# A recommendation tower on one core: pair products in quarters of the array's columns, padded tables, a tenth table looked up by matmul

## The chip, the cores and the metric

The kernel runs on 1 core of one Trainium2 chip. The metric is the device time of one execution, in microseconds (us); lower is better. Engines: PE (TensorE matmul), PEld (its weight loads), DVE (VectorE), ACT (ScalarE), POOL (GpSimd) and SP (SyncE, which here only issues DMAs).

## What is computed

For each of 2048 samples, 26 table rows of 128 numbers are looked up by id, and with the sample's 128 dense features they make 27 fields. The dot products of all pairs of different fields (351) go, between two copies of the dense features, through three layers. All is fp32.

```python
sd = jnp.einsum('bfd,bd->bf', sparse_values, dense_features)
ss = jnp.einsum('bfd,bgd->bfg', sparse_values, sparse_values)
pairs = ss[:, iu, ju]                                   # iu, ju: upper triangle, k=1
z = jnp.concatenate([dense_features, sd, pairs], axis=1)
...
h = jnp.concatenate([z, r_dense_features], axis=1)      # 607 columns
h = jnp.maximum(h @ W_top1 + b_top1, 0.0)               # 512
h = jnp.maximum(h @ W_top2 + b_top2, 0.0)               # 256
y = h @ W_top3                                          # 1
```

Twelve of the tables have 1000 rows, the others 1250, 12500 or 125000.

## The kernel before

**Tiles, units, steps.** The batch is 16 tiles of 128 samples; two tiles are a unit (256 samples). The order of each engine is written out by hand: after a start-up for unit 0 there are steps s = 1 to 16 of eight slots m each, and every engine's code walks through the same loops. In step s, PE multiplies the pairs of tile s−1, transposes the gathered rows of tile s, selects rows for unit (s+1)//2, and does the seven pieces of the layers for tile s−2 (PIECE_AT). After step 16 come the layers of the last tile.

**Lookup by gather.** The 17 tables outside CHOICE are gathered per tile by POOL: one indirect DMA (line 368) brings 128 rows, one per partition, into a ring `rows` of ROWS_RING = 40 such blocks. From the 41st on, a gather waits until the block it overwrites has been transposed (`lots_turned`, line 367). PE transposes them in lots of up to four (line 578; 17 blocks make lots of 4, 4, 4, 4 and 1) into PSUM tiles `turned`, and ACT copies each lot into `eT` (line 471), which holds the fields with the 128 features on the partitions, samples in 32 groups of four.

**Lookup by matmul.** The 9 tables in CHOICE (1000 rows) lie in SBUF, split in two parts that sum to the fp32 value: `table_hi` (ACT, line 458, rounded) and `table_lo` (DVE, line 395, the remainder). A table is 8 cells of 125 rows. DVE makes one-hot columns for the 256 samples of a unit (line 389) from ids that SP spreads over the partitions (line 260), and PE multiplies each cell's hi and lo parts with them into `chosen_ps` (`select`, lines 565 and 567: 16 matmuls of 256 columns per table and unit). ACT copies the sum into `eT` (line 481), and the dense features beside it (line 489).

**Pair products.** `multiply` (line 582) works on one tile. For each of 32 groups of four samples it runs two matmuls, one per half of the array's columns: two samples' 54 fields as weights, their 52 columns as moving data, so that a 54x52 block holds two samples' products (and crossed ones that nobody reads). The position (0, 0) or (0, 64) in the column direction is given to each. An fp32 matmul is two matmul instructions and two weight loads, so a tile has 128 and 128. They come in four batches of eight groups; two PSUM tiles `product` alternate. Batches 0 and 1 run at slot 0 of the step, 2 and 3 at slot 2. Each batch is copied into `gram` (line 500 on ACT; from tile 13 on line 405 on DVE for the odd ones), SP stores it to a DRAM scratch (line 286) and brings the pairs back as rows (line 295), `pairs`, which the first layer reads (line 618). `multiply` of a tile waits until all its lots, chosen tables and dense features are in `eT`.

**Start-up.** SP loads the 9 tables one after the other, in two DMAs each (lines 270 and 271), into raw rooms inside `eT` and `gram` that nobody needs yet, mixed with spread ids. ACT rounds a table, DVE subtracts and makes one-hots, PE selects; ACT copies chosen tables and transposed lots between. Then `copy_dense`, and step 1 begins.

Of the kernel before, what the change touches and what calls it, by code (L numbers as in the profile page):

```python
# [24 lines left out]
BATCH = 8  # L25
BATCHES = GROUPS // BATCH

PAIR = 2
HALF = P // 2
USED = HALF + PAIR * FIELDS  # L30

CHOICE = [25, 24, 23, 22, 20, 18, 13, 12, 7]
PER_UNIT = [9] * 8
# [3 lines left out]
CP = SELECTED_ROWS // CELLS  # L39
# [21 lines left out]

SLOTS = 8
# [5 lines left out]
ROWS_RING = 40  # L68
# [31 lines left out]
def batches_at(m):  # L100

    return {0: (0, 1), 2: (2, 3)}.get(m, ())
# [54 lines left out]
def dlrm_tower(nc, xT_in, ids_rows, ids_cols, tables, W_top1, b_top1, W_top2, b_top2, W_top3, out):  # L157
    N1, N2 = W_top1.shape[1], W_top2.shape[1]
    assert N1 == L1 * P and N2 == L2 * P and W_top1.shape[0] == 2 * P + PAIRS
    assert all(tables[t].shape[0] == SELECTED_ROWS == CP * CELLS for t in CHOICE)  # L160
# [3 lines left out]
    with ExitStack() as ctx:  # L164
# [6 lines left out]
        def sem(name):  # L171
# [8 lines left out]
        table_lo = sb("table_lo", [P, NS, CELLS, P], F32R)  # L180
        rows = sb("rows", [P, ROWS_RING, P])
        onehot = sb("onehot", [P, PARTS_RING, PART, UNIT], F32R)
        eT = sb("eT", [P, ET_RING, GROUPS, QUAD, FIELDS])
        gram = sb("gram", [P, 2, PAIR, COLS, GROUPS])
# [14 lines left out]
        raws = [flat[:, k * CELLS * P:(k + 1) * CELLS * P] for flat, count in (  # L199
                    (eT[:, 2:4, :, :, :].rearrange("p t q i f -> p (t q i f)"), 6),  # L200
                    (gram[:, :, :, :, :].rearrange("p b i g q -> p (b i g q)"), 3)) for k in range(count)]
        RAWS = len(raws)
# [51 lines left out]
        def _(sp):  # L254
# [9 lines left out]
            def load_table(k):  # L264
                if k >= RAWS:
                    sp.wait_ge(table_hi_ready, k - RAWS + 1)
                    sp.wait_ge(table_lo_ready, k - RAWS + 1)
                raw = raws[k % RAWS]
                flat = tables[CHOICE[k]].rearrange("(p c) d -> p (c d)", p=CP)
                sp.dma_start(raw[0:112, :], flat[0:112, :]).then_inc(raw_in[k], 16)  # L270
                sp.dma_start(raw[112:CP, :], flat[112:CP, :]).then_inc(raw_in[k], 16)
# [7 lines left out]
            def store(T):  # L279
# [4 lines left out]
                for i in range(QUAD if T < TILES - 1 else QUAD // 2):  # L284
                    at = HALF * (i // PAIR) + FIELDS * (i % PAIR)
                    sp.dma_start(cells[i], gram[at:at + FIELDS, T % 2, i % PAIR, :, :])\  # L286
                      .then_inc(gram_stored[T % 2], 16)
# [21 lines left out]
            for k in range(3, NS):  # L309
                load_table(k)  # L310
                if k + 1 < PER_UNIT[0]:
                    load_spread(0, k + 1)
            load_x(1)
            for k in range(3):
# [11 lines left out]
                         allow_slow_non_contiguous=True).then_inc(w_in, 16)  # L326
            load_x(2)
# [47 lines left out]
        def _(dve):  # L375
# [17 lines left out]
            def lower_part(k):  # L393
                dve.wait_ge(table_hi_ready, k + 1)
                nc.vector.tensor_tensor(table_lo[0:CP, k, :, :].rearrange("p c d -> p (c d)"),  # L395
                                        raws[k % RAWS][0:CP, :],
                                        table_hi[0:CP, k, :, :].rearrange("p c d -> p (c d)").bitcast(F32),
                                        ALU.subtract).then_inc(table_lo_ready, 1)

            def copy_products(T, m):  # L400
                at = T * BATCHES + m
                if m < 2 and T >= 2:
# [3 lines left out]
                    gram[0:USED, T % 2, :, :, m * BATCH:(m + 1) * BATCH].rearrange("p i g k -> p k (i g)"),  # L406
                    product[m % 2][0:USED, 0:BATCH * PAIR * COLS].rearrange("p (k c) -> p k c", k=BATCH))\
# [18 lines left out]
            for k in range(NS):  # L426
# [7 lines left out]
            for s in range(1, TILES + 1):  # L434
                if s == 2:
# [19 lines left out]
        def _(act):  # L455
            def upper_part(k):
                act.wait_ge(raw_in[k], 32)
                nc.scalar.copy(table_hi[0:CP, k, :, :].rearrange("p c d -> p (c d)"), raws[k % RAWS][0:CP, :])\
# [34 lines left out]
            def copy_products(T, m):  # L493
                at = T * BATCHES + m
                if T == 0 and m == 0:
                    act.wait_ge(table_lo_ready, NS)
                if m < 2 and T >= 2:
# [3 lines left out]
                    gram[0:USED, T % 2, :, :, m * BATCH:(m + 1) * BATCH].rearrange("p i g k -> p k (i g)"),  # L501
                    product[m % 2][0:USED, 0:BATCH * PAIR * COLS].rearrange("p (k c) -> p k c", k=BATCH))\
                  .then_inc(products_out[1], 1)

            def finish_products():
# [5 lines left out]
                for i in range(QUAD // 2, QUAD):  # L511
                    at = HALF * (i // PAIR) + FIELDS * (i % PAIR)
                    act.dma_start(cells[i], gram[at:at + FIELDS, T % 2, i % PAIR, :, :])\
# [19 lines left out]
            for s in range(1, TILES + 1):  # L533
                for m in range(SLOTS):
# [14 lines left out]
        def _(pe):  # L549
            def select(u, cells):  # L550

                for q in cells:
                    k, c = divmod(q, CELLS)
                    i = FIRST_SPREAD[u] + k
                    at = FIRST_SPREAD[u] * TABLE_PARTS + q // PART
                    if c == 0:
                        if k >= max(PER_UNIT[:u], default=0):
                            pe.wait_ge(table_hi_ready, k + 1)
                            pe.wait_ge(table_lo_ready, k + 1)
# [125 lines left out]
```

## Time and profile before

| | |
|---|---|
| time, median of three runs | 378.99 us (378.97, 378.99, 379.76) |
| the profiled execution | 378.06 us |
| its span, first to last instruction | 376.2 us |
| mean granted TensorE clock | 0.982 of full speed |
| PE / PEld busy | 338.0 us (90%) / 325.8 us (87%) |
| POOL busy | 260.7 us (69%) |
| DVE busy | 225.4 us (60%) |
| ACT busy | 152.3 us (40%) |

Times inside the run count from the span's start. The chain of work that ended last is followed back from the last instruction to what released it each time. "issue" is idle time in which an engine waited for nothing that the profile shows. A matmul's duration includes the pipeline's depth, so many overlap; the pace is read from starts and from whole blocks. The row groups below are in the order of the prediction.

### The profile page before, as it was taken

The numbers are of one execution on the slowest core, as the hardware profiler recorded it, in microseconds if no ns is written. First come the engines' busy times: TensorE is split into PE (matmuls) and PEld (weight loads), VectorE is DVE, ScalarE is ACT, GpSimd is POOL, SyncE is SP. The second block draws the span as 40 slices with busy tenths as digits, with TensorE's granted clock in tenths as the row PEclk, the third lists the DMA queues.
The fourth block names the chain that finished last, engine by engine and source line by source line (L and its number), as shares of the span: only waits on it lengthen the run. The fifth ranks groups of instructions, "written<-read, shape, count | busy, mean of one in ns | idle before, by whom it ended". The sixth has DMA issues, their size and how long they took to land.

```text
span 376.2 us, 10477 instructions
## 1 busy us (share of the span) xinstructions
PE 338.0 (90%) x4312; PEld 325.8 (87%) x4312; DVE 225.4 (60%) x705; ACT 152.3 (40%) x228; POOL 260.7 (69%) x279
## 2 busy tenths in 40 slices
PE   2767699899999999999999999989999999996966
PEld 1655599799999899999999999989988999985956
DVE  1989958465755766664756575564756585731212
ACT  2254465326363534445453626344443524331200
POOL 5777777777777777777777777777777777776000
PEclk9999999999999999999999999999999999998788
DMA  7999797645535555565545454555453452424120
GB/s 182 213 223 233 184 217 134 124 102 108 119 96 118 129 102 118 103 121 122 117 101 114 107 127 92 115 117 117 111 107 101 95 116 82 102 64 98 23 47 1
DMA packets 75924, 44.22 MB, mean 118 GB/s; under 512 B 53298, under 2 KB 69794, under 8 KB 75878
## 3 DMA queue, kind: packets, MB, share of 16 engines
q1 hardware_dynamic: 65528, 25.44, 34.0%
q0 software_dynamic: 8704, 17.84, 19.9%
q8 instruction: 34, 0.56, 0.6%
q10 hardware_dynamic: 1646, 0.29, 0.5%
q14 instruction: 12, 0.10, 0.1%
HBM read 37.78 MB, written 5.76 MB: 116 GB/s over the span
## 4 chain that ended last, share of the span: by engine, by line
PE 61%; DMA 12%; POOL 11%; DVE 6%; issue 5%; SPq 2%; ACT 1%; POOLq 0%; DVEq 0%; ACTq 0%
PE chosen_ps L565 12%; PE chosen_ps L567 12%; POOL rows L368 11%; PE product L596 11%; PE layer_ps L618 10%; PE turned L578 7%; PE layer_ps L624 6%; DMA rows<-in_tbl,ids 5%; DMA eT<-in_tbl 4%; DVE onehot L389 4%; PE layer_ps L613 3%; DMA pairs<-gram_dram 2%; DVE table_lo L395 1%; PE layer_ps L629 1%; SPq L286 1%
## 5 line engine op out<-in xcount | busy, mean ns | idle before, releaser
L368 POOL DMA_INDIRECT rows<-in_tbl,ids x272 | 259.9, 956 | 84.4 <-issue 77.4
L389 DVE TENSOR_SCALAR onehot<-ids_spread,row_of 128x256 fp32r<-128x256 int32 x576 | 180.7, 380 | 15.4 <-PE chosen_ps L567 14.6
L565 PE MATMUL chosen_ps<-onehot,table_hi 125*128 125x256 f32 x576 | 152.9, 301 | 16.1 <-DVE onehot L389 16.1
L567 PE MATMUL chosen_ps<-onehot,table_lo 125*128 125x256 f32 x576 | 143.9, 285 | 0.0
L565 PEld LDWEIGHTS chosen_ps<-onehot,table_hi 125*128 125x128 f32 x576 | 110.8, 192 | 19.8 <-issue 10.3
L567 PEld LDWEIGHTS chosen_ps<-onehot,table_lo 125*128 125x128 f32 x576 | 111.1, 193 | 0.0
L471 ACT COPY eT<-turned 128x512 f32<-128x512 f32 (+1 forms) x80 | 51.5, 643 | 74.8 <-PE turned L578 66.8
L500 ACT COPY gram<-product 118x416 f32<-118x416 f32 x58 | 50.0, 912 | 60.2 <-PE product L596 53.5
L418 DVE TENSOR_SCALAR h1T<-layer_ps,b 128x128 f32<-128x128 f32 x64 | 22.4, 351 | 77.6 <-PE layer_ps L618 76.1
L481 ACT COPY eT<-chosen_ps 128x256 f32<-128x256 f32 x72 | 46.0, 639 | 43.6 <-PE chosen_ps L567 43.6
L596 PE MATMUL product<-eT 128*54 128x52 f32 x2048 | 59.6, 218 | 1.8 <-ACT eT L489 1.3
L618 PE MATMUL layer_ps<-pairs,w1p 117*128 117x128 f32 x384 | 55.9, 284 | 4.3 <-DMA pairs<-gram_dram 4.3
L596 PEld LDWEIGHTS product<-eT 128*54 128x54 f32 x2048 | 55.7, 134 | 4.4 <-issue 1.4
L618 PEld LDWEIGHTS layer_ps<-pairs,w1p 117*128 117x128 f32 x384 | 50.2, 199 | 4.7 <-DMA pairs<-gram_dram 4.7
L578 PE MATMUL turned<-ident,rows 128*128 128x128 f32 x272 | 45.6, 283 | 5.8 <-DMA rows<-in_tbl,ids 5.8
L578 PEld LDWEIGHTS turned<-ident,rows 128*128 128x128 f32 x272 | 30.9, 142 | 9.3 <-DMA rows<-in_tbl,ids 7.7
L624 PE MATMUL layer_ps<-h1T,w 128*128 128x128 f32 x256 | 33.5, 276 | 1.1 <-DVE h1T L418 1.1
L624 PEld LDWEIGHTS layer_ps<-h1T,w 128*128 128x128 f32 x256 | 31.2, 192 | 1.4 <-DVE h1T L418 1.4
L421 DVE TENSOR_SCALAR h2T<-layer_ps,b 128x128 f32<-128x128 f32 x32 | 11.1, 348 | 29.4 <-PE layer_ps L624 28.8
L613 PE MATMUL layer_ps<-xT,w1d 128*128 128x128 f32 x128 | 25.6, 282 | 0.0
L613 PEld LDWEIGHTS layer_ps<-xT,w1d 128*128 128x128 f32 x128 | 20.6, 198 | 0.1
L629 PEld LDWEIGHTS layer_ps<-w,h2T 128*128 128x128 f32 x64 | 8.4, 191 | 7.0 <-DVE h2T L421 7.0
(20 smaller groups left out, 49.4 us busy)
## 6 DMA issues: line engine op xcount, KB each, us to landing
ids_spread<-in_ids_rows SPq DMA_DIRECT2D x72, 128.0 KB
gram_dram<-gram SPq DMA_DIRECT2D x62, 87.8 KB
rows<-in_tbl,ids POOLq DMA_INDIRECT x272
eT<-in_tbl SPq DMA_DIRECT2D x6, 448.0 KB
pairs<-gram_dram SPq DMA_DIRECT2D x31, 58.5 KB
gram<-in_tbl SPq DMA_DIRECT2D x3, 448.0 KB
xT<-in_xT SPq DMA_DIRECT2D x8, 128.0 KB, 5.6
w1p<-in_W_top SPq DMA_DIRECT2D x1, 702.0 KB
```

Source lines behind the costliest of these rows:

```text
L368: nc.gpsimd.indirect_dma_start(out=rows[:, at % ROWS_RING, :], out_offset=None, in_=tables[TABLE_OF[f]], in_offset=bass.IndirectOffsetOnAx ...
L389: made = nc.vector.tensor_scalar(onehot[:, at % PARTS_RING, j, :], ids_spread[:, i % IDS_RING, :], row_of[:, c:c + 1], None, ALU.is_equal)
L471: nc.scalar.copy(eT[:, T % ET_RING, :, :, f0:f0 + k].rearrange("p q i f -> p i q f"), turned[L % 2][:, 0:k, :].rearrange("p f (i q) -> p i ...
L481: nc.scalar.copy(eT[:, t:t + 2, :, :, FIELDS - 1 - k].rearrange("p t q i -> p t i q"), chosen_ps[i % 2][:, 0:UNIT].rearrange("p (t i q) -> ...
L500: nc.scalar.copy(gram[0:USED, T % 2, :, :, m * BATCH:(m + 1) * BATCH].rearrange("p i g k -> p k (i g)"), product[m % 2][0:USED, 0:BATCH * ...
L565: nc.tensor.matmul(chosen_ps[i % 2][:, 0:UNIT], table_hi[0:CP, k, c, :], hot, start=(c == 0), stop=False)
L567: last = nc.tensor.matmul(chosen_ps[i % 2][:, 0:UNIT], table_lo[0:CP, k, c, :], hot, start=False, stop=(c == CELLS - 1))
L578: last = nc.tensor.transpose(turned[L % 2][:, k, :], rows[:, (FIRST_ROW[T] + f - 1) % ROWS_RING, :], ident[:, :])
L596: last = nc.tensor.matmul(product[m % 2][half * HALF:half * HALF + PAIR * FIELDS, k * PAIR * COLS:(k + 1) * PAIR * COLS], eT[:, T % ET_RIN ...
L613: nc.tensor.matmul(bank[:, 0:P], w1d[:, p * P:(p + 1) * P], xT[:, u % X_RING, first:first + P], start=True, stop=False)
L618: last = nc.tensor.matmul(bank[:, 0:P], w1p[0:PC, c, p * P:(p + 1) * P], pairs[0:PC, u % 2, c, first:first + P], start=False, stop=(c == C ...
L624: last = nc.tensor.matmul(bank[:, 0:P], w2[:, c, (p - L1) * P:(p - L1 + 1) * P], h1T[:, c, first:first + P], start=(c == 0), stop=(c == L1 ...
```

## The change

Six edits belong together.

**Quarters.** Each of a group's four samples has a matmul of its own: 27 fields as weights, 26 as moving data, at column position 0, 32, 64 or 96. A tile has 128 fp32 matmuls, 256 matmul instructions and 256 weight loads. A batch is 16 groups, so that its PSUM tile has 416 columns used as before, and there are two batches, both at slot 0. `gram` is half as large, two copies per tile are left of four, and SP's stores read one quarter each.

```diff
@@ multiply
                 for k in range(BATCH):
                     q = m * BATCH + k
-                    for half in range(QUAD // PAIR):
-                        first = half * PAIR
-                        last = nc.tensor.matmul(product[m % 2][half * HALF:half * HALF + PAIR * FIELDS,
-                                                               k * PAIR * COLS:(k + 1) * PAIR * COLS],
-                                                eT[:, T % ET_RING, q, first:first + PAIR, :].rearrange("p i f -> p (i f)"),
-                                                eT[:, T % ET_RING, q, first:first + PAIR, 1:FIELDS],
-                                                start=True, stop=True, tile_position=(0, half * HALF))
+                    for i in range(QUAD):
+                        last = nc.tensor.matmul(product[m % 2][QUARTER * i:QUARTER * i + FIELDS,
+                                                               k * COLS:(k + 1) * COLS],
+                                                eT[:, T % ET_RING, q, i, :], eT[:, T % ET_RING, q, i, 1:FIELDS],
+                                                start=True, stop=True, tile_position=(0, QUARTER * i))
@@ batches_at
-    return {0: (0, 1), 2: (2, 3)}.get(m, ())
+    return range(BATCHES) if m == 0 else ()
```

**Padded tables.** The host appends 24 rows of zeros to each table in CHOICE, so that a cell has 128 rows; a table is one DMA on 128 partitions.

**A tenth table.** CHOICE has ten entries; units 0 to 2 select nine tables, units 3 to 7 (tiles 6 to 15) ten. These ten tiles gather 16 rows, in four lots of four. The tenth table is loaded behind the weights and split at the beginning of step 3.

**Every other table whole in unit 0.** Only tables 1, 3, 5 and 7 are split before unit 0 uses them. Tables 0, 2, 4, 6 and 8 are used there as they were loaded, in 8 fp32 matmuls (16 instructions) each, and split behind that: on ACT between the later chosen copies and ahead of `copy_dense`, on DVE between the one-hots of unit 1.

**Raw rooms.** Six in `eT`, one in `gram`, one of its own (`raw_room`); loads 7 and 9 wait for the split that frees their room.

**The ring** of gathered rows has 32 blocks.

```diff
@@ constants
-BATCH = 8
+BATCH = 16
-CHOICE = [25, 24, 23, 22, 20, 18, 13, 12, 7]
-PER_UNIT = [9] * 8
+CHOICE = [25, 24, 23, 22, 20, 18, 13, 12, 7, 6]
+PER_UNIT = [9, 9, 9, 10, 10, 10, 10, 10]
+PADDED_ROWS = P * CELLS
+SPLIT_FIRST = [1, 3, 5, 7]
+LATER_SPLITS = {3: range(PER_UNIT[0], NS)}
+ROOM_AFTER = {7: 3, 9: 1}
-ROWS_RING = 40
+ROWS_RING = 32
@@ load_table
-                sp.dma_start(raw[0:112, :], flat[0:112, :]).then_inc(raw_in[k], 16)
-                sp.dma_start(raw[112:CP, :], flat[112:CP, :]).then_inc(raw_in[k], 16)
+                sp.dma_start(raws[k], tables[CHOICE[k]].rearrange("(p c) d -> p (c d)", p=P))\
+                  .then_inc(raw_in[k], 16)
@@ vector: start-up
+            for k in range(PER_UNIT[0]):
+                make_part(0, 2 * k)
+                if k in SPLIT_FIRST:
+                    lower_part(k)
+                make_part(0, 2 * k + 1)
+            for n, k in enumerate(SPLIT_ORDER[len(SPLIT_FIRST):PER_UNIT[0]]):
                 lower_part(k)
-                if k < PER_UNIT[0]:
-                    make_part(0, 2 * k)
-                    make_part(0, 2 * k + 1)
-            for h in range(PARTS_RING):
-                make_part(1, h)
+                if n < PARTS_RING:
+                    make_part(1, n)
@@ copy_chosen
                     free(2 * u + 1)
+                    if u == 1:
+                        act.wait_ge(table_lo_ready, PER_UNIT[0])
@@ scalar: start-up
-            upper_part(0)
             upper_part(1)
             for k in range(PER_UNIT[0]):
-                if k + 2 < NS:
-                    upper_part(k + 2)
                 copy_chosen(0, k)
                 if k in EARLY_LOTS:
                     copy_lot(0, EARLY_LOTS[k])
+                for n in {0: [3], 2: [5], 4: [7], 6: [0], 7: [2], 8: [4, 6, 8]}.get(k, []):
+                    upper_part(n)
             copy_dense(0)
@@ select
+                    if whole:
+                        last = nc.tensor.matmul(chosen_ps[i % 2][:, 0:UNIT], raws[k][:, c * P:(c + 1) * P],
+                                                hot.bitcast(F32), start=(c == 0), stop=(c == CELLS - 1))
```

How instructions stand, on PE at the head of step 15, the last step with gathered rows (product: pair products; turned: transposes; layer_ps: layers; L596 x32 is one batch of 8 groups in two halves), before:

```order
L629 MATMUL layer_ps<-w,h2T 128x1 x2
L596 MATMUL product<-eT 54x52 x32
L578 MATMUL turned<-ident,rows 128x128 x4
L613 MATMUL layer_ps<-xT,w1d 128x128
L618 MATMUL layer_ps<-pairs,w1p 128x128 x3
L613 MATMUL layer_ps<-xT,w1d 128x128
L618 MATMUL layer_ps<-pairs,w1p 128x128 x3
L596 MATMUL product<-eT 54x52 x32
L578 MATMUL turned<-ident,rows 128x128 x4
```

and after (L619 x128 is the whole tile):

```order
L651 MATMUL layer_ps<-w,h2T 128x1 x2
L619 MATMUL product<-eT 27x26 x128
L602 MATMUL turned<-ident,rows 128x128 x4
L635 MATMUL layer_ps<-xT,w1d 128x128
L640 MATMUL layer_ps<-pairs,w1p 128x128 x3
L635 MATMUL layer_ps<-xT,w1d 128x128
L640 MATMUL layer_ps<-pairs,w1p 128x128 x3
L602 MATMUL turned<-ident,rows 128x128 x4
```

The two blocks of products have become one at the step's head, with twice as many matmuls in all.

On PE at the end of step 15 and in step 16, with the last tile's last lots (turned) and its products, before:

```order
L618 MATMUL layer_ps<-pairs,w1p 128x128 x3
L578 MATMUL turned<-ident,rows 128x128 x4
L624 MATMUL layer_ps<-h1T,w 128x128 x8
L629 MATMUL layer_ps<-w,h2T 128x1 x2
L578 MATMUL turned<-ident,rows 128x128 x5
L596 MATMUL product<-eT 54x52 x64
L613 MATMUL layer_ps<-xT,w1d 128x128
L618 MATMUL layer_ps<-pairs,w1p 128x128 x3
```

and after:

```order
L640 MATMUL layer_ps<-pairs,w1p 128x128 x3
L646 MATMUL layer_ps<-h1T,w 128x128 x8
L602 MATMUL turned<-ident,rows 128x128 x4
L651 MATMUL layer_ps<-w,h2T 128x1 x2
L602 MATMUL turned<-ident,rows 128x128 x4
L619 MATMUL product<-eT 27x26 x128
L635 MATMUL layer_ps<-xT,w1d 128x128
L640 MATMUL layer_ps<-pairs,w1p 128x128 x3
```

The last tile's rows now come as lots of four only (L578 x5 was a lot of four and one of one), and its products as 128 smaller matmuls. On POOL the list of gathers is 262 long and not 272, and 230 of them wait for a transposed lot, where 232 did.

On ACT, the end of the start-up of unit 0 and the first copies of products (L458/L473 rounding, L481/L498 chosen tables, L471/L486 lots, L489/L506 dense features, L500/L517 products), before:

```order
L481 COPY eT<-chosen_ps 128x2x4x32 [waits parts_used]
L458 CAST table_hi<-gram 125x1024 [waits raw_in8]
L481 COPY eT<-chosen_ps 128x2x4x32 [waits parts_used]
L471 COPY eT<-turned 128x4x32x4 [waits lots_turned]
L481 COPY eT<-chosen_ps 128x2x4x32 [waits parts_used]
L471 COPY eT<-turned 128x4x32 [waits lots_turned]
L481 COPY eT<-chosen_ps 128x2x4x32 [waits parts_used]
L489 COPY eT<-xT 128x2x4x32 [waits x_in0]
L500 COPY gram<-product 118x8x52 [waits products_ready,table_lo_ready]
```

and after:

```order
L498 COPY eT<-chosen_ps 128x2x4x32 [waits parts_used]
L486 COPY eT<-turned 128x4x32 [waits lots_turned]
L473 CAST table_hi<-eT 128x1024 [waits raw_in2]
L498 COPY eT<-chosen_ps 128x2x4x32 [waits parts_used]
L473 CAST table_hi<-eT 128x1024 [waits raw_in4]
L473 CAST table_hi<-eT 128x1024 [waits raw_in6]
L473 CAST table_hi<-eT 128x1024 [waits raw_in8]
L506 COPY eT<-xT 128x2x4x32 [waits x_in0]
L517 COPY gram<-product 123x16x26 [waits products_ready,table_lo_ready]
```

The roundings of tables 2, 4, 6 and 8 now stand between the last chosen copies and ahead of the copy of the dense features.

## Rows read from the trace of the kernel before

**Rows 1.** Costliest groups on the page: line engine op out<-in xcount | busy, mean ns | idle, releaser.

```profile
L368 POOL DMA_INDIRECT rows<-in_tbl,ids x272 | 259.9, 956 | 84.4 <-issue 77.4
...
L596 PE MATMUL product<-eT 128*54 128x52 f32 x2048 | 59.6, 218 | 1.8 <-ACT eT L489 1.3
```

**Rows 2.** Waits of POOL: tile, line, releaser: total us, count, mean us.

```profile
POOL rows L368 <- PE turned L578: 5.2, 17, 0.3
```

**Rows 3.** Timeline of POOL: start us, us, engine line op out<-in xcount [idle before <-releaser].

```profile
3.41 1.10 POOL L368 DMA_INDIRECT rows<-in_tbl,ids  x1 [1.84 <-DMA ids<-in_ids_cols]
...
222.18 0.94 POOL L368 DMA_INDIRECT rows<-in_tbl,ids  x1 [0.30 <-PE turned L578]
...
344.99 0.94 POOL L368 DMA_INDIRECT rows<-in_tbl,ids  x1 [0.30 <-issue]
```

**Rows 4.** Windows: us, busy (x) of PE PEld DVE ACT POOL, clock, DMA share, GB/s.

```profile
83.14:124.04 40.90, 40.36 (x548) 39.71 (x550) 25.64 (x88) 18.34 (x28) 31.08 (x33) 1.00 0.53 113
246.20:288.90 42.70, 40.67 (x538) 39.57 (x538) 25.88 (x87) 18.43 (x28) 32.33 (x35) 1.00 0.51 109
...
331.60:348.60 17.00, 12.90 (x199) 11.54 (x198) 4.18 (x10) 4.84 (x7) 10.98 (x12) 0.93 0.37 81
348.60:376.20 27.60, 21.11 (x232) 20.13 (x232) 6.28 (x16) 1.77 (x2) 0.00 (x0) 0.80 0.13 22
```

**Rows 5.** The chain that ended last: start us, us, what.

```profile
189.96 0.67 PE layer_ps L618 x6
190.62 1.74 PE product L596 x64
...
243.54 5.86 DMA rows<-in_tbl,ids
249.45 0.66 PE turned L578 x4
...
344.99 2.61 DMA rows<-in_tbl,ids
348.60 5.39 PE product L596 x128
```

**Rows 6.** Windows, line 596 alone on PEld: us, busy (loads touched), clock, DMA.

```profile
185.10:185.12 0.02, 0.02 (x6) 1.00 0.91 307
185.10:185.15 0.05, 0.05 (x8) 1.00 1.54 379
185.10:185.18 0.08, 0.08 (x8) 1.00 1.60 410
185.10:185.20 0.10, 0.10 (x10) 1.00 1.43 379
```

**Rows 7.** Timeline of PE, first product, first lot of step 1, two selects.

```profile
45.55 1.81 PE L596 MATMUL product<-eT 128*54 128x52 f32 x64 [1.28 <-ACT eT L489]
...
47.29 0.66 PE L578 MATMUL turned<-ident,rows 128*128 128x128 f32 x4
...
188.97 0.28 PE L567 MATMUL chosen_ps<-onehot,table_lo 125*128 125x256 f32 x1
189.09 0.28 PE L565 MATMUL chosen_ps<-onehot,table_hi 125*128 125x256 f32 x1
```

**Rows 8.** Windows of the start-up, columns as in rows 4.

```profile
8.00:16.00 8.00, 4.96 (x25) 4.66 (x25) 7.41 (x18) 2.46 (x4) 6.17 (x7) 1.00 1.01 206
...
24.00:32.00 8.00, 5.86 (x42) 5.04 (x42) 7.57 (x19) 4.22 (x7) 6.17 (x7) 1.00 1.06 223
```

**Rows 9.** Timeline of ACT: last rounding, last chosen copy, last two lots.

```profile
37.74 1.05 ACT L458 CAST table_hi<-gram 125x1024 fp32r<-125x1024 f32 x1 [1.85 <-DMA gram<-in_tbl]
...
44.31 0.63 ACT L481 COPY eT<-chosen_ps 128x256 f32<-128x256 f32 x1 [2.89 <-PE chosen_ps L567]
...
347.46 1.09 ACT L471 COPY eT<-turned 128x512 f32<-128x512 f32 x2 [4.51 <-PE turned L578]
```

**Rows 10.** Timeline of DVE, the last copy of products.

```profile
354.04 0.88 DVE L405 COPY gram<-product 118x416 f32<-118x416 f32 x1 [1.22 <-PE product L596]
```

More of the change, by code:

```diff
@@ L60 @@
 FIRST_SPREAD = [sum(PER_UNIT[:u]) for u in range(UNITS + 1)]
+SPLIT_FIRST = [1, 3, 5, 7]
+LATER_SPLITS = {3: range(PER_UNIT[0], NS)}
+ROOM_OF = [("eT", 0), ("own", 0), ("eT", 1), ("gram", 0), ("eT", 2), ("eT", 3), ("eT", 4), ("gram", 0), ("eT", 5), ("own", 0)]
+ROOM_AFTER = {7: 3, 9: 1}
+SPLIT_ORDER = SPLIT_FIRST + [k for k in range(NS) if k not in SPLIT_FIRST]
 SLOTS = 8
@@ L159, in dlrm_tower @@
     assert N1 == L1 * P and N2 == L2 * P and W_top1.shape[0] == 2 * P + PAIRS
-    assert all(tables[t].shape[0] == SELECTED_ROWS == CP * CELLS for t in CHOICE)
+    assert all(tables[t].shape[0] == PADDED_ROWS for t in CHOICE)
     out_v = out.rearrange("(p t) o -> p (t o)", p=P)
@@ L195, in dlrm_tower @@
         y_all = sb("y_all", [P, TILES])
[L199 to L202, printed above, removed]
+        rooms = {name: flat[:, :count * CELLS * P].rearrange("p (n e) -> p n e", n=count) for name, flat, count in (
+                     ("own", raw_room[:, :], 1), ("gram", gram[:, :, :, :].rearrange("p b g q -> p (b g q)"), 1),
+                     ("eT", eT[:, 2:4, :, :, :].rearrange("p t q i f -> p (t q i f)"), 6))}
+        raws = [rooms[name][:, n, :] for name, n in ROOM_OF]
         w1x = h1T[:, :, :].rearrange("p c s -> p (c s)").rearrange("p (h n) -> p h n", h=2)
@@ L308, in _ @@
             load_x(0)
-            for k in range(3, NS):
+            for k in range(3, PER_UNIT[0]):
                 load_table(k)
@@ L326, in _ @@
                          allow_slow_non_contiguous=True).then_inc(w_in, 16)
+            for k in range(PER_UNIT[0], NS):
+                load_table(k)
             load_x(2)
@@ L401, in copy_products @@
                 at = T * BATCHES + m
-                if m < 2 and T >= 2:
+                if T >= 2:
                     dve.wait_ge(gram_stored[T % 2], stored(T - 2))
@@ L530, in _ @@
                     copy_lot(0, EARLY_LOTS[k])
+                for n in {0: [3], 2: [5], 4: [7], 6: [0], 7: [2], 8: [4, 6, 8]}.get(k, []):
+                    upper_part(n)
             copy_dense(0)
             for s in range(1, TILES + 1):
+                for k in LATER_SPLITS.get(s, []):
+                    upper_part(k)
                 for m in range(SLOTS):
@@ L555, in select @@
                     at = FIRST_SPREAD[u] * TABLE_PARTS + q // PART
+                    whole = u == 0 and k not in SPLIT_FIRST
                     if c == 0:
-                        if k >= max(PER_UNIT[:u], default=0):
-                            pe.wait_ge(table_hi_ready, k + 1)
-                            pe.wait_ge(table_lo_ready, k + 1)
+                        if whole:
+                            pe.wait_ge(raw_in[k], 16)
+                        elif u <= 1 or k >= PER_UNIT[u - 1]:
+                            pe.wait_ge(table_hi_ready, SPLIT_ORDER.index(k) + 1)
+                            pe.wait_ge(table_lo_ready, SPLIT_ORDER.index(k) + 1)
                         if i >= 2:
@@ L677 @@
         named[name] = np.ascontiguousarray(inputs[name])
+    for t in CHOICE:
+        assert named[f"tbl_{t}"].shape[0] == SELECTED_ROWS
+        named[f"tbl_{t}"] = np.pad(named[f"tbl_{t}"], ((0, PADDED_ROWS - SELECTED_ROWS), (0, 0)))
     arrays = {f"in_{name}": a for name, a in named.items()}
```

62 lines of the change are left out of this document (30 added, 32 removed).

## The prediction

> **What bounds the kernel now.** I read the costliest groups first, then the waits of the engine they name, then stretches of the run in table form, then the chain of work that ended last, and single instructions at the end.
>
> The largest group that never pauses is GpSimd's row gather: 272 of 0.956 us, and the idle time ahead of them is put down to "issue", which means that they waited for nothing the profile shows [rows 1]. On TensorE they waited 17 times, 0.3 us each [rows 2], no longer than the 0.30 us gap that every gather has anyway [rows 3]. The stream runs from 3.41 to 344.99: 271 intervals of 1.26 us; from the 222.18 one on, 98 intervals of 1.253 us [rows 3]. A tile has 17 gathers, so the stream delivers a tile each 17 × 1.253 = 21.3 us.
>
> TensorE is the other candidate. Two steps from 83.14 took 40.90 us, 20.45 each, with 40.36 of it busy: here TensorE sets the pace. From 246.20 on two steps take 42.70, which is two tiles of gathers, and TensorE is idle for 2.0 of them [rows 4]. The change of regime stands in the chain: at 243.54 it follows a gather's landing of 5.86 us, and TensorE's transposes of those rows start as that ends, at 249.45 [rows 5]. So TensorE, late from the start-up, is 0.85 us per step quicker than the gathers, catches up with them near 249, and then waits for them. From 331.60 to 348.60 it is busy for only 12.90 of 17.00 us, and in the tail the granted clock is 0.80 [rows 4]. The last gather lands at 344.99 + 2.61 = 347.60, the last tile's products start at 348.60 [rows 5], and 27.60 us later the program ends [rows 4].
>
> **The gathers removed.** Tiles 6 to 15 gather 16 rows and not 17: 10 gathers less, all before the last one. With an unbroken stream the last starts 10 × 1.253 = 12.5 us sooner, at 332.46, and with the 2.61 us it takes to land [rows 5], ends at 335.07. This counts only if TensorE keeps up; with today's 3.48 us of products it would not, since a tenth table costs it more (below) and the gathers then need only 16 × 1.253 = 20.05 us per tile.
>
> **The tenth table's price on TensorE.** Ten against nine tables are 16 more matmuls per unit of two tiles, 8 per step, started 0.12 us apart [rows 7]: 0.96 us. One row's transposition goes, 0.59 us per four in most rows of the chain and 0.66 in the one shown [rows 5], so 0.15. Per step +0.81, in ten steps. The copy to the fields (0.63 [rows 9]) and one-hots on VectorE lie beside TensorE and have room: neither engine is what ends a wait here.
>
> **The products in quarters: the term all hangs on.** Now a tile has 128 matmul instructions (each fp32 product is two) in two blocks of 64, 1.74 us each [rows 5]: p = 3.48 us, 27.2 ns per instruction. After it has 256, each of 27 loaded and 26 streamed columns. No row shows a quarter, so I bound it. A 128-column fp32 instruction takes 0.67/6 = 112 ns [rows 5], 0.87 ns a column; one after the other, 54 columns would take 47 ns. They take 27.2, so the two halves must run at once. The weight loads of one block say so directly: in windows that all begin at 185.10, the loads touched are 6, then 8, still 8 at 80 ns, then 10 [rows 6]. Loads begin two together, some 50 ns after the pair before; the issue is done with both in well under that time, and then nothing begins. So 27.2 is a pair's 54 ns divided by two, and not a price of issue.
> Lower end: four quarters run at once, and a set of four of half the width takes half a pair's 54 ns. 64 sets × 27 ns = 1.74 us. Middle: only two run at once, 128 × 27 = 3.48. Upper end: each instruction costs its 27.2 ns whatever its width, 256 × 27.2 = 6.96. I take 1.9, a tenth over the lower end (four must begin in the time of two), because the paired starts are the nearest row. It needs 256 instructions and their loads in 1.9 us, 7.4 ns each, where two begin together today.
> The Trainium skill, "TensorE: Matmul & The Clock Gate", Part 1, says that matmuls start no closer than about 25 ns however few columns they have. An estimate from that figure is 256 × 25 = 6.4 us per tile, near my upper end. The starts in pairs [rows 6] speak against applying it across column tiles, and "TensorEngine Tiling (Array Packing)", Key Properties, says that tiles operate independently, which agrees with them; whether four do is shown by no run here.
>
> **TensorE's new pace.** A step becomes 20.45 − 1.58 = 18.87 us with nine tables, 19.68 with ten, against 21.3 and 20.05 of gathers. TensorE is quicker in both. If TensorE alone set the pace, tile 15's products would start at 83.14 + 2 × 20.45 + 10 × 21.26 + 12.9 = 349.5, changed by 15 × (p − 3.48); 12.9 is the last step's busy time [rows 4]. With p = 1.9 that is 325.8, well ahead of the gathers' 337.0 below. Gathers set the end as long as p is under 2.65.
>
> **The end.** The last lot now holds four rows and not one: three more transpositions, 0.45, and a copy of four rows; the two copies (of four and one row) took 1.09 together [rows 9]. I allow 1.9 us from landing to products, today's 1.0 plus 0.9: start 337.0 instead of 348.60. There the 128 instructions took 5.39 us [rows 5], 1.55 times the 3.48 at full clock; 1.9 × 1.55 = 2.95. The last copy (0.88 [rows 10]) has the same 416 columns, and with its gaps the store starts at 337.0 + 2.95 + 0.96 = 340.9; before, it was 348.60 + 5.39 + 0.96 = 354.95. Behind that store, the 21.25 us of store, bring-back and layers are untouched.
>
> **The start-up, and edits at nothing.** DMA is full from 8 to 32 us (share 1.01 and 1.06 [rows 8]); the last table's rounding starts at 37.74 [rows 9] and the first product at 45.55 [rows 7]. Using five tables whole spares ScalarE and VectorE their splits for the moment, but tables still arrive at DMA's pace; padding adds 2.4% to them, some 0.5 us of those 24. Behind the last landing stand a whole table (16 instructions of 0.12 to 0.22 us), its copy 0.63, and then, on ScalarE ahead of the dense copy, three roundings of 1.05 that were done earlier before: 37.7 plus 6 to 9 us, so 44 to 46.5. I take no change; 1 us of either sign is covered, since TensorE catches up with the gathers later anyhow. If the cover goes (p above 2.65), it counts in full.
> The ring of 32: gather 49, due at 3.41 + 49 × 1.26 = 65, needs tile 1's first lot turned, which TensorE does at about 47.3 [rows 7]; 17 us to spare. Later the ring is two whole tiles, 40 us of gathers, against a landing of 5.86 and a step of 20. At nothing. SyncE loads the tenth table behind the weights, before the loads of x for units 2 and 3, not needed for a step; its splitting at step 3 is 1.05 on ScalarE and 1.2 on VectorE beside TensorE's backlog. Half as many product copies (two per tile, not four) free 1.8 us per tile on the copying engines, worth nothing while TensorE or gathers pace.
>
> **The sum.** Span: 376.20 − 11.6 (start of the last products: −12.5 + 0.9) − 2.45 (the block itself) = 362.1. The profiled run's time was 378.06, 1.86 more than its span, and 0.93 below the median of 378.99. 362.1 + 1.86 + 0.93 = **364.9 us**.
>
> **Rivals.**
> B, *only two quarters run at a time*, so the change doesn't shorten the products: p = 3.48, the tenth table's cost stays, TensorE sets the pace to the end: 349.5 + 3.48 + 1.0 + 21.25 + 2.79 = 378.0. For it: no row has four. Against it: halves are placed by the same kind of column position and do overlap.
> C, *instructions have a price of their own*, 27.2 ns at the extreme: p = 6.96, 349.5 + 52.2 + 6.96 + 1.0 + 21.25 + 2.79 = 433.7, slower. The point from which it decides: 349.5 + 15 (p − 3.48) + p + 25.0 = 379.0, p = 3.54, which is 13.8 ns per instruction. For it: the count of TensorE's product instructions doubles, and the densest block the trace has is 64 in 1.74. Against: [rows 6]. By the page's 25 ns, as said an estimate, this case would end at 378.0 + 16 × (6.4 − 3.48) = 424.7.
> A2, *four run at once but issue bites in part*, p from 2.65 to 3.45: 365 to 377.5 by the same formula.
> D, *the gathers, now alone in setting the end, get waits of their own* (ring, or the tables' DMA): the 17 waits of 0.3 [rows 2] come on top of the gap, 17 × 0.3 = 5.2 us; half of that to double, 367.5 to 375.
>
> **How the numbers follow.** Forecast (gathers pace, p under 2.65): 0.66, 361 to 368. A2 0.10, B 0.08, C 0.12, D 0.04. A measurement here tells 0.2%, so same means 378.2 to 379.8. Faster: forecast, A2, D and two thirds of B, 0.82 after a small deduction; same: rest of B and the low end of C, 0.05; slower: 0.13. The range goes from 360.5 (tail at full clock: block 1.9 and layers some 3 us shorter) up to 377.5, the end of A2; outside are C, most of B and little else.
>
> **What would show it.** Right: gathers still 1.25 us apart to the last, which starts near 332; the product block of 128 instructions about 0.95 us; steps after 150 us of 20.05, with TensorE idle in each of them; the last products near 337. Wrong: a product block of 1.7 us or more with TensorE busy throughout (B), of over 3 us (C), or gaps of over 0.3 us ahead of gathers (D).

## The result, and the profile after

The changed kernel takes **438.37 us** (434.04 to 441.72), the kernel before 378.98 on the same chip: a ratio of 1.157, interval 1.151 to 1.162. The longest of the four runs, 441.72, is the profiled one; without it the median is 437.27 and the ratio of medians 1.154. The forecast of 364.9 missed by 73 us and had the wrong sign. The time lies near rival C's 433.7, but the runs below show that the price on which C rests is not the cause.

The page of the kernel after first: the engine totals, the instruction queue's DMA row (packets, MB, share), and the two groups that answer to [rows 1].

```profile
PE 366.3 (83%) x6430; PEld 348.4 (79%) x6430; DVE 233.1 (53%) x743; ACT 132.7 (30%) x195; POOL 253.2 (58%) x269
...
q8 instruction: 51, 0.84, 0.8%
...
L379 POOL DMA_INDIRECT rows<-in_tbl,ids x262 | 252.4, 963 | 118.3 <-issue 72.6
...
L619 PE MATMUL product<-eT 128*27 128x26 f32 x4096 | 55.2, 198 | 48.1 <-issue 40.4
```

The products' busy time did not grow with their number (59.6 us in [rows 1], 55.2 for twice as many now). What is new is 40.4 us of idle time ahead of product matmuls with the releaser "issue": nothing that the profile shows was waited for. The gathers, 262 as counted, are no longer an unbroken stream. The waits of both engines, as tile, line, releaser: total us, count, longest:

```profile
PE product L619 <- issue: 40.4, 18, 4.1
```

```profile
POOL rows L379 <- PE turned L602: 43.8, 23, 7.0
```

In [rows 2] (whose last number is the longest wait as well) POOL's waits on TensorE were 5.2 us in all; now single ones last up to 7.0. The order of cause is plain from this: TensorE is late, and the gathers, which need its transposes to free the ring, wait for it. The chain of work around the products of tile 2 (tiles count from 0), start us, us, what:

```profile
86.76 0.51 PE product L619 x19
87.27 3.40 issue
90.68 1.39 PE product L619 x61
92.07 1.05 PE turned L602 x4
```

and the same stretch as windows, columns as in [rows 4]:

```profile
84.42:87.27 2.85, 2.56 (x182) 2.06 (x183) 2.85 (x10) 0.37 (x1) 2.05 (x3) 1.00 0.71 100
87.27:90.68 3.41, 0.01 (x2) 0.00 (x1) 1.39 (x3) 0.51 (x1) 2.68 (x3) 1.00 0.93 148
90.68:92.07 1.39, 1.39 (x75) 1.26 (x75) 0.00 (x0) 0.00 (x0) 1.08 (x2) 0.51 0.25 71
92.07:94.20 2.13, 2.13 (x12) 2.13 (x12) 0.00 (x0) 1.54 (x2) 1.52 (x3) 0.52 0.19 52
```

TensorE runs 182 of the 256 matmuls, stands for 3.4 us in the middle of a block that waits for no semaphore, and runs the rest, and the first transposes and selects behind it, at a granted clock of 0.51 (1.2 GHz). Four transposes are 1.05 us there against 0.66 in [rows 5]. The 16 blocks, from the first product's start to the last's, are 4.4 to 7.9 us long, 5.9 on average, against 3.48 in two blocks before.

**Where in the program it stands.** Counting TensorE's records in the trace (loads, matmuls and the 242 others) from the first one on, the matmul behind each stop has this many ahead of it; five of the stops:

```
resumes at us   matmul of the block   records ahead of it   number modulo 256
 90.68                183                  2241                  193
114.01                159                  3010                  194
137.84                143                  3778                  194
191.31                215                  5570                  194
416.55                182                 12737                  193
```

All 16 stops of over 0.9 us inside product blocks (1.4 to 4.1 us) are at 193 or 194. The instruction queue's row fits that: before, it was

```profile
PE 338.0 (90%) x4312; PEld 325.8 (87%) x4312; DVE 225.4 (60%) x705; ACT 152.3 (40%) x228; POOL 260.7 (69%) x279
...
q8 instruction: 34, 0.56, 0.6%
```

17 packets less, with (12860 − 8624) = 4236 fewer loads and matmuls: 249 per packet of 16 KB. Code comes to TensorE in pieces of 256 instructions. Cut to the 1.2 us from 88.2 to 89.4, inside the stop, the DMA view has one such packet:

```profile
q8 instruction: 1, 0.02, 5.2%
```

and in the 0.9 us ahead of it none. The matmuls resume 1.4 us after that packet has ended. In all 16 stops they do so 1.3 to 1.6 us after a packet of this queue has landed. Over the run no two such packets begin closer than 3.4 us. This is theory **F**: a dense block uses up its code faster than the next piece comes. A block of 512 instructions always holds two borders, and TensorE takes some 2 us from one to the next (here from 85.03 to 87.08).

The Trainium skill, "Runtime: NRT & Kernel Launch", Instruction fetch mechanics, says that code is refilled in blocks of 16 KiB, 256 instructions, while the current one runs; the trace agrees with the size. It also calls the cost of crossing a border mostly hidden, and gives TensorE room for 2048 instructions. Here the measurement differs: TensorE stands 1.4 to 4.1 us at a border, and the packet that frees it is still in flight when the stop begins, in 15 of the 16.

### The profile page after: what moved, and what is told of

Read it like the earlier page. It is cut to its first block, busy times and chain, and to the rows that moved or that the text cites. A ratio compares the mean times of both kernels' runs of the same rounds, so it can differ in the third digit from the quotient of the medians.

```text
span 439.7 us, 14714 instructions
## 1 busy us (share of the span) xinstructions
PE 366.3 (83%) x6430; PEld 348.4 (79%) x6430; DVE 233.1 (53%) x743; ACT 132.7 (30%) x195; POOL 253.2 (58%) x269
## 4 chain that ended last, share of the span: by engine, by line
PE 74%; issue 13%; DVE 5%; DMA 3%; POOL 2%; ACT 1%; ACTq 0%
PE chosen_ps L589 16%; PE chosen_ps L591 15%; PE product L619 12%; PE layer_ps L640 10%; PE turned L602 7%; PE layer_ps L646 7%; DVE onehot L400 4%; PE layer_ps L635 3%; POOL rows L379 2%; DMA rows<-in_tbl,ids 2%; PE layer_ps L651 2%; PE chosen_ps L586 2%; DMA pairs<-gram_dram 1%; DVE h2T L432 1%; ACT table_hi L473 1%
## 5 line engine op out<-in xcount | busy, mean ns | idle before, releaser
L400 DVE TENSOR_SCALAR onehot<-ids_spread,row_of 128x256 fp32r<-128x256 int32 x616 | 189.5, 375 | 89.2 <-PE chosen_ps L591 84.2
L589 PE MATMUL chosen_ps<-onehot,table_hi 128*128 128x256 f32 x576 | 165.4, 317 | 5.1 <-DVE onehot L400 4.7
L591 PE MATMUL chosen_ps<-onehot,table_lo 128*128 128x256 f32 x576 | 154.0, 298 | 0.0
L589 PEld LDWEIGHTS chosen_ps<-onehot,table_hi 128*128 128x128 f32 x576 | 120.5, 209 | 8.5 <-DVE onehot L400 7.7
L591 PEld LDWEIGHTS chosen_ps<-onehot,table_lo 128*128 128x128 f32 x576 | 120.1, 209 | 0.1
L619 PE MATMUL product<-eT 128*27 128x26 f32 x4096 | 55.2, 198 | 48.1 <-issue 40.4
L619 PEld LDWEIGHTS product<-eT 128*27 128x27 f32 x4096 | 46.7, 110 | 55.6 <-issue 52.9
L498 ACT COPY eT<-chosen_ps 128x256 f32<-128x256 f32 x77 | 49.2, 639 | 98.8 <-PE chosen_ps L591 80.0
L486 ACT COPY eT<-turned 128x512 f32<-128x512 f32 (+1 forms) x70 | 46.1, 659 | 78.7 <-PE turned L602 76.7
L517 ACT COPY gram<-product 123x416 f32<-123x416 f32 x29 | 25.5, 879 | 91.0 <-PE product L619 91.0
L586 PE MATMUL chosen_ps<-onehot,eT 128*128 128x256 f32 x80 | 20.9, 421 | 3.0 <-DMA eT<-in_tbl 3.0
L586 PEld LDWEIGHTS chosen_ps<-onehot,eT 128*128 128x128 f32 x80 | 16.8, 215 | 6.0 <-DMA eT<-in_tbl 3.4
```

Source lines behind the costliest of these rows:

```text
L400: made = nc.vector.tensor_scalar(onehot[:, at % PARTS_RING, j, :], ids_spread[:, i % IDS_RING, :], row_of[:, c:c + 1], None, ALU.is_equal)
L486: nc.scalar.copy(eT[:, T % ET_RING, :, :, f0:f0 + k].rearrange("p q i f -> p i q f"), turned[L % 2][:, 0:k, :].rearrange("p f (i q) -> p i ...
L498: nc.scalar.copy(eT[:, t:t + 2, :, :, FIELDS - 1 - k].rearrange("p t q i -> p t i q"), chosen_ps[i % 2][:, 0:UNIT].rearrange("p (t i q) -> ...
L586: last = nc.tensor.matmul(chosen_ps[i % 2][:, 0:UNIT], raws[k][:, c * P:(c + 1) * P], hot.bitcast(F32), start=(c == 0), stop=(c == CELLS - 1))
L589: nc.tensor.matmul(chosen_ps[i % 2][:, 0:UNIT], table_hi[:, k, c, :], hot, start=(c == 0), stop=False)
L591: last = nc.tensor.matmul(chosen_ps[i % 2][:, 0:UNIT], table_lo[:, k, c, :], hot, start=False, stop=(c == CELLS - 1))
```

## The experiments

Three theories were set against each other: F; **P**, rival C of the prediction, a price of 20 to 27 ns for each product instruction on TensorE itself; and **O**, that one of the other edits (start-up, padding, ring, tenth table) lost the time. Ratios are to the kernel before on the same chip.

**Quarters alone, and all but the quarters.** First the kernel before with nothing but the products of `multiply` in quarters, in one block (with `gram` half as large, two raw rooms get a place of their own).

```diff
-                    for half in range(QUAD // PAIR):
...
+                    for i in range(QUAD):
+                        last = nc.tensor.matmul(product[m % 2][QUARTER * i:QUARTER * i + FIELDS,
+                                                               k * COLS:(k + 1) * COLS],
+                                                eT[:, T % ET_RING, q, i, :], eT[:, T % ET_RING, q, i, 1:FIELDS],
+                                                start=True, stop=True, tile_position=(0, QUARTER * i))
```

> The kernel before with products in quarters, one block of 256 matmul instructions at slot 0, and nothing else of the change (nine tables, unpadded, all split in the first unit, ring of 40). Theories F and P: products of about 6 us per tile and some 1.5 us more at a low clock behind each stall against 3.48, less the 0.85 us per step by which TensorE led: 405 to 425. Theory O: 360 to 380.

427.55 us, ratio 1.137 (1.129 to 1.145): 2.6 us above the range of F and P, and far above O's. Quarters alone bring most of the whole change's loss (ratio 1.157). The wait row is like that of the kernel after, and though the list of instructions is another one, its 19 stops of over 0.6 us inside product blocks are again all at 193 or 194 modulo 256:

```profile
PE product L593 <- issue: 48.0, 22, 4.9
```

Then the changed kernel with halves and nine tables.

```diff
-BATCH = 16
+BATCH = 8
-PER_UNIT = [9, 9, 9, 10, 10, 10, 10, 10]
+PER_UNIT = [9] * 8
```

> The changed kernel with products in halves as before (four lots, two at slot 0, two at slot 2) and nine tables in every unit: what is left of the change is padding, whole tables in the first unit, the raw rooms and the ring of 32. Theories F and P both: the lost time lies in the quarters, so this runs like the kernel before, 376 to 382. If the start-up, the ring or the padding were to blame (theory O): above 395.

378.59 us, ratio 1.003 (1.000 to 1.005), as expected. Theory O falls for start-up, padding and ring; the tenth table is not in this run. The prediction's "no change" for start-up, padding and ring holds: the first product starts 2.4 us earlier (43.2 against 45.6), and nothing of it is left, since the last gather starts at 345.76, as the stream is as long as ever.

**The same instructions, less dense.** If an instruction has a price, it has it anywhere; if code runs dry, it helps to put other work between. The 256 matmuls stay, in lots (groups k0 to k1 of batch n).

```diff
-                    for n in batches_at(m):
-                        multiply(s - 1, n)
+                    for n, k0, k1 in CHUNKS_AT.get(m, []):
+                        multiply(s - 1, n, k0, k1)
```

> The changed kernel with the same 256 quarter matmul instructions per tile, but issued in four lots of eight groups at slots 0 to 3 of the step, with selects and layers between, in place of one block at slot 0. Theory F (TensorE's code arrives in pieces of 256 instructions, the next some 4.4 us after the one before was begun, so a dense block of 512 runs dry once): the first half step now holds some 200 instructions per 2.9 us, 256 in 3.6 us, so stalls shrink from 1.6 to 4.4 us per tile to under 1 each; time 370 to 390. Theory P (each product instruction costs TensorE its own 20 to 27 ns wherever it stands): unchanged, 430 to 442.

390.97 us, ratio 1.037 (1.032 to 1.043), 1 us above F's range; single stops are still up to 2.3 us long, not under 1. P falls: with the same 4096 product matmuls, 47 us are gone, and so is most of the idle time:

```profile
PE product L622 <- issue: 10.3, 11, 2.3
```

> The changed kernel with the 256 quarter matmuls in two lots, at slots 0 and 2, as the halves were. Theory F: each lot has 256 instructions, and the step as a whole is long enough for its 3.2 pieces of code; a stall of 0 to 3 us per lot, as the borders happen to lie: 395 to 425, between the one block (438) and four lots (391). A price for each instruction: 430 to 442.

393.45 us, ratio 1.044 (1.039 to 1.050), just better than the expected 395 to 425; 6.4 us of such idle time are left in 6 waits. A lot of 256 instructions holds one border, and two lots proved enough to give most of the code time to arrive.

> As the four lots, but six lots (5, 5, 6, 5, 5, 6 groups) at slots 0 to 5. Theory F: about 160 instructions per 2.7 us, 256 in 4.3 us, so no or hardly any stall is left; a product lot of 48 instructions runs in about 0.4 us; TensorE's step is near 20 us and the gathers set the pace: 364 to 374, the upper end if the later stores make the layers wait for their pairs. Theory P: 430 to 442, as p stays near 6.

441.27 us, ratio 1.170 (1.164 to 1.177). The expectation of 364 to 374 failed, though not on F's account: the stops are gone, and another wait has come.

```profile
PE layer_ps L644 <- DMA pairs<-gram_dram: 40.8, 15, 5.7
...
PE product L622 <- issue: 2.3, 2, 2.0
```

The last lot at slot 5 makes the store late, and the layers two steps on stand 2.7 us on average for pairs that are still in flight. I had named this wait and taken it too small.

Why do four lots without much idle time still lose? The timeline of TensorE (start us, us, operation, count) shows a whole lot of the four-lot kernel, and one of the six-lot kernel:

```profile
193.78 0.74 PE L622 MATMUL product<-eT 128*27 128x26 f32 x64
```

```profile
188.33 0.54 PE L622 MATMUL product<-eT 128*27 128x26 f32 x40
```

24 more matmuls cost 0.74 − 0.54 = 0.20 us, 8.3 ns each, so 256 would flow in 2.1 us: the pace of quarters that run four at a time, near the prediction's 1.9. But a lot also costs some 0.2 us however small it is (0.54 less 40 × 8.3 ns), and some have gaps inside. A window of two steps in the four-lot kernel, and its chain at the first lot:

```profile
190.20:234.20 44.00, 42.70 (x810) 40.49 (x810) 28.11 (x94) 15.95 (x23) 33.33 (x36) 1.00 0.55 111
```

```profile
190.29 0.60 PE product L622 x47
190.89 0.35 issue
191.24 0.25 PE product L622 x4
191.49 0.10 issue
191.59 0.24 PE product L622 x3
```

This lot takes 1.54 us. The other three of the step take 0.67, 0.87 and 0.67 in the chain, together 3.75, and the four of the next step 3.36. That is no less than the 3.48 of the halves: what the lots save in stops they give back at their edges and in gaps. The step of 22.0 us is 1.55 longer than the 20.45 before, much as the tenth table costs in the last runs below (1.8).

**Half of the code.** Every batch multiplies its first 8 groups only, so half of the pair products is left out; the block has 128 matmuls, and meets one border.

```diff
-                for k in range(BATCH):
+                for k in range(BATCH // 2):
```

> The changed kernel, but only every batch's first 8 of 16 groups are multiplied (half of the pair products is left out), in one block of 128 matmuls and 128 weight loads. Theory F (code arrives in pieces of 256 instructions, about 4.4 us from the beginning of one to the use of the next): the block of 256 instructions crosses one border and the code behind it had time to arrive, so stalls inside the block are under 0.5 us per tile, products take 1.0 to 1.5 us, TensorE is quicker than the gathers, the last gather starts near 332 and the time is 359 to 367, which is the sum of the prediction less the products left out of the tail. If the gathers, the shorter ring or the whole tables held the rest of the loss (theory O): above 375.

366.17 us, ratio 0.969 (0.965 to 0.972), as F expected. A block in mid-run, the last gather and the last products:

```profile
203.65 1.86 PE L619 MATMUL product<-eT 128*27 128x26 f32 x128
```

```profile
334.83 0.95 POOL L379 DMA_INDIRECT rows<-in_tbl,ids  x1 [0.31 <-issue]
```

```profile
341.77 1.46 PE product L619 x86
```

The gathers are an unbroken stream again, one each 1.25 us, TensorE waits for some of their landings (7 times, 5.5 us), and the last starts 10.2 us before [rows 3]'s, where 12.5 were forecast. So the part of the sum that rests on the ten gathers was sound to 2 us, and needed only a TensorE that keeps up. This kernel has the tenth table, the ring of 32 and the whole tables in it, so theory O falls as the main cause; what the tenth table does cost is measured in the last two runs.

**Moving the border.** The decisive run: 64 transposes of the identity, 128 instructions, at the head of TensorE's program.

```diff
+            for n in range(64):
+                nc.tensor.transpose(product[n % 2][:, 0:P], ident[:, :], ident[:, :])
             for k in range(PER_UNIT[0]):
```

> The changed kernel with 64 more transposes of the identity (64 matmuls and 64 weight loads, 128 instructions) at the head of TensorE's program, and nothing else. Theory F: the stall in each product block lies where a border of 256 instructions falls, so it moves by 128 instructions, 64 matmuls, either way: where the changed kernel stops after matmul 182, 158, 142, 214 and 182 of 256 (tiles 2, 3, 4, 6, 7), this one stops after 118 or 246, 94 or 222, 78 or 206, 150 or 22, 118 or 246. Theory B (the block's own doing: a PSUM bank, the half of the block, a count of outstanding matmuls): the stalls stay at the same matmuls. The time stays within 430 to 446 in both.

447.6 us in one run, 1.6 us above the expected span of times. The timeline's product pieces of tiles 2, 4 and 6 in the kernel after; the count of a piece says after how many matmuls it stops:

```profile
84.35 2.92 PE L619 MATMUL product<-eT 128*27 128x26 f32 x182
90.68 1.39 PE L619 MATMUL product<-eT 128*27 128x26 f32 x74 [3.40 <-issue]
...
133.07 2.09 PE L619 MATMUL product<-eT 128*27 128x26 f32 x142
137.84 1.53 PE L619 MATMUL product<-eT 128*27 128x26 f32 x114 [2.68 <-issue]
...
185.15 3.40 PE L619 MATMUL product<-eT 128*27 128x26 f32 x214
191.31 0.75 PE L619 MATMUL product<-eT 128*27 128x26 f32 x42 [2.75 <-issue]
```

and with the border moved:

```profile
89.86 1.46 PE L619 MATMUL product<-eT 128*27 128x26 f32 x118
94.73 2.16 PE L619 MATMUL product<-eT 128*27 128x26 f32 x128 [3.41 <-issue]
98.73 0.34 PE L619 MATMUL product<-eT 128*27 128x26 f32 x10 [1.84 <-issue]
...
141.84 3.12 PE L619 MATMUL product<-eT 128*27 128x26 f32 x206
148.16 0.70 PE L619 MATMUL product<-eT 128*27 128x26 f32 x50 [3.20 <-issue]
...
192.08 2.09 PE L619 MATMUL product<-eT 128*27 128x26 f32 x150
197.80 1.50 PE L619 MATMUL product<-eT 128*27 128x26 f32 x106 [3.62 <-issue]
```

182 became 118 (and 246), 142 became 206, 214 became 150: each by 64 matmuls, as F had it to the instruction, and tiles 3 and 7 stop where F said too (222; 118 and 246). A bank, the half of the block or a count of matmuls in flight would not have moved. That other DMAs hold the packets up is not the main part either: the last tile's products start behind the last gather, DMA is at 0.13, and they stop all the same, though no DMA packet of any kind begins from 414.30 to 416.55.

```profile
412.57 1.73 PE L619 MATMUL product<-eT 128*27 128x26 f32 x181 [0.76 <-ACT eT L486]
416.55 0.82 PE L619 MATMUL product<-eT 128*27 128x26 f32 x75 [2.25 <-issue]
```

```profile
412.00:439.70 27.70, 16.96 (x360) 15.91 (x360) 5.41 (x15) 1.38 (x2) 0.00 (x0) 0.92 0.13 23
```

**The gain without the quarters.** The tenth table in halves, first late (units 6 and 7), then early (units 2 and 3, `[9, 9, 10, 10, 9, 9, 9, 9]`), with a ring of 28, three raw rooms in `gram`, and the raw tenth table in `pairs`, which is free until step 1's bring-back; it is loaded ahead of the weights and split in step 1.

```diff
-PER_UNIT = [9, 9, 9, 10, 10, 10, 10, 10]
+PER_UNIT = [9, 9, 9, 9, 9, 9, 10, 10]
-ROWS_RING = 32
+ROWS_RING = 28
```

> The start-up, padding and halves of the third run, with the tenth table used in units 6 and 7 alone (tiles 12 to 15, 4 gathers less) and a ring of 28. TensorE leads the gathers by some 0.8 us per step and idles in the last steps, so four steps of 0.81 us more find room there: the last gather starts 4 x 1.25 = 5.0 us sooner, the four-row last lot gives back 0.9: 372 to 376 against 377 to 379 before. If TensorE sets the end there: 377 to 379.

378.0 us, ratio 1.001 (0.999 to 1.004): no gain, where 372 to 376 was expected; it came out as the expectation's second case, that TensorE sets the end. The last products start at 350.56, behind TensorE. The four steps with ten tables took 23.7, 21.7, 22.7 and 22.1 us; the third as a window:

```profile
292.50:315.20 22.70, 21.78 (x281) 21.11 (x281) 15.58 (x53) 9.48 (x14) 17.20 (x19) 1.00 0.53 107
```

> Like the run with the late tenth table (halves, padded, whole tables in unit 0, ring of 28), but the tenth table is used in units 2 and 3 (tiles 4 to 7). There TensorE sets the pace and falls behind by 4 x 0.8 to 1.7 us, which its lead at the end (10 us on paper, 78.9 + 12 x 20.45 + 12.9 = 337 against 347.6) covers; the gathers win 4 x 1.25 = 5.0 us: last products near 343.5, time 372 to 375. If a step with ten tables costs TensorE more than 2.5 us: 377 to 380.

372.8 us, ratio 0.989 (0.985 to 0.993): as expected, and 1.1% faster than the kernel before, clear of noise. Two steps with ten tables, two later ones with nine, the last gather and the last products:

```profile
78.20:122.30 44.10, 42.65 (x554) 41.38 (x553) 27.84 (x95) 18.73 (x28) 33.39 (x35) 1.00 0.52 113
166.50:207.00 40.50, 39.96 (x538) 39.30 (x537) 25.30 (x87) 18.04 (x27) 30.68 (x33) 1.00 0.50 111
```

```profile
340.97 0.94 POOL L383 DMA_INDIRECT rows<-in_tbl,ids  x1 [0.30 <-issue]
```

```profile
344.87 3.25 PE product L625 x64
```

The last gather starts 4.0 us sooner than in [rows 3], and TensorE, which was slower by 1.8 us in each of these steps (44.1 against 40.5 in two), had time to catch up behind them. Only 0.81 of the 1.8 was in the prediction. The chain of the two steps with ten tables shows the rest: three times it passes through one-hots of VectorE that a select waits for,

```profile
88.84 1.16 DVE onehot L404 x4
96.59 1.24 DVE onehot L404 x4
113.69 1.31 DVE onehot L404 x4
```

and in the two steps with nine tables it never does. In the chain these one-hots stand behind VectorE's work on the layers (h1T, h2T), which waits for TensorE; that this order is what makes them late was not tested by a run of its own. Against the two steps with nine tables, the selects lose 1.7 us more in such gaps, 0.85 per step.

## Why the prediction was wrong

**The step that failed** is "It needs 256 instructions and their loads in 1.9 us, 7.4 ns each, where two begin together today": I priced how fast TensorE can begin instructions and never asked how fast it is given them. The trace of before had the number to ask with: 34 packets of code in 376.2 us, 11 us apart on average. Two of them, 512 instructions, were to be used up in 1.9 us. In place of the 1.9 the run shows 5.9 us per tile, 2.5 of them (40.4 in 16 tiles) spent standing for code.

**p.** Forecast 1.9; 2.1 if it flowed throughout, 5.9 as it ran. By the prediction's own formula, tile 15's products would start at 349.5 + 15 × (5.9 − 3.48) = 385.8. They start at 412.57. Of the other 27 us, some 10 are the tenth table's (ten steps, 1.0 us more than I gave it, below; an estimate from the runs in halves). The remaining 17 go with the clock: from 40 to 412 us the granted clock is 0.91 on average,

```profile
40.00:412.00 372.00, 317.20 (x5901) 304.53 (x5901) 195.19 (x641) 114.58 (x172) 224.42 (x234) 0.91 0.44 94
```

because it is at half (1.2 GHz) for 68 of the 372 us, in 13 stretches, 12 of which begin inside a stop or within 0.8 us behind one. TensorE is busy for 44 of these 68 us outside the product blocks, which costs it some 22 us, so the sum closes to about 5 us and no better. The run with quarters alone, without a tenth table, has the same rest: blocks of 6.45 us on average give 349.5 − 8.1 + 15 × 2.97 = 386, and its last products start at 400.8, 15 us later, with 39 such us at half clock, some 20 lost. The prediction had no such term: it treated idle TensorE as free, and behind each stop it is slow.

**The rivals.** C's number was near by luck, through errors that cancel: its 27.2 ns per instruction is disproved (8.3 ns when it flows), while the clock loss and the tenth table's full price were not in it. B's, two at a time, falls with the same 8.3 ns. The argument from [rows 6], that the array takes column tiles side by side, held, and said nothing about code. The floor of about 25 ns between starts, for which the prediction cited the Trainium skill, "TensorE: Matmul & The Clock Gate", Part 1, does not hold for matmuls on different column tiles.

**What held.** The gathers: 1.25 us apart, ten fewer worth 10 of the forecast 12.5 us, once TensorE keeps up. The start-up at nothing, the ring of 32 at nothing (with four lots, POOL's waits on TensorE are 0.3 us each, as before). **The tenth table** was mis-sized: +1.8 us per step in the early run and about 2 in the late one, not +0.81. The eight more matmuls account for the 0.81; the sentence that failed is that the one-hots on VectorE "lie beside TensorE and have room", since selects wait for them, 0.85 us per step in the early run.

## What to carry to other kernels

Splitting matmuls multiplies instructions, and TensorE's code arrives in pieces of 256, which begin no closer than 3.3 us in any run here: before making a block denser, count its loads and matmuls against the time it is to run in (512 in 2.1 us cannot be fed, 550 in a step of 20 us can). An idle gap of "issue" in the midst of a block that waits for no semaphore, at the same place modulo 256 in the instruction list, is code that is late; moving the list by some instructions proves it. And where two engines are nearly balanced, as here, load shifted from one to the other paid early, with time left to catch up, and not late.

## What was unexpected of the hardware

Stops of 1.4 to 4.1 us at borders of 256 instructions, with a granted clock of 0.51 from 90.68 to 94.20 behind a stop of 3.4 us. Blocks of quarters also have small gaps of 0.2 to 0.3 us, at changing places (after matmul 53, 77, 132 and 151 of tile 2's block), with the half blocks too: the 128 matmuls shown took 1.86 us where 128 × 8.3 ns and 0.2 make 1.3. With these gaps a tile's quarters would not run in 2.1 us even without the long stops. What the gaps are is open, and so is why the next piece of code is not fetched earlier.
